# Whole copies of the first products by ScalarE, later net steps, and a values' product in halves

## What was changed

The values' product goes out as two parts of 375 queries per row, one every second round, in place of four parts of 187 or 188, one every round. ScalarE copies both halves of H from PSUM to SBUF (one buffer in place of two), and VectorE multiplies from SBUF in the following round. ScalarE also copies the routed second products (`copy_y`) that VectorE copied before; the shared ones stay on VectorE. `tanh` stands after the exponential of a later round, not of the same one. The first and second bf16 parts of the projections move to rounds of their own, and projection tiles, row scatters (five groups, not four), the row additions (seven steps, not four), the placing tile and the reading of the first two experts' numbers move to other rounds. The slot of H is now free for TensorE when ScalarE's copy is done (`h1_copied`).

```diff
-PV_COLS = ((0, 188), (188, 375), (375, 563), (563, 750))
+PV_COLS = ((0, 375), (375, 750))
+PV_AT = {k: (k - PV_FROM - 1) // 2 for k in range(PV_FROM + 1, TILES, 2)}
-PRE_AFTER = {2: (0, 1), 8: (2,), 10: (3,), 12: (4,), 14: (5,), 16: (6,), 18: (7,), 20: (8,)}
+PRE_AFTER = {2: (0,), 5: (1,), 9: (2,), 11: (3,), 13: (4,), 15: (5,), 17: (6,), 19: (7,), 21: (8,)}
-PLACE_AFTER = 7
+PLACE_AFTER = 8
-ADD_AT = (2, 3, 5, 6)
+ADD_AT = {0: (0, 2), 1: (2, 3), 2: (3, 5), 3: (5, 7), 5: (7, 9), 6: (9, 11), 7: (11, 12)}
 # what frees a slot
             if kind == "H":
-                return [(hh_ready, U * (b + tile[2]) + k + 1)]
+                return [(h1_copied, U * (b + tile[2]) + k + 1)]
 # ScalarE
+                if tile[0] == "X" and tile[2] is not None and tile[2] >= SH:
+                    copy_y(b + tile[3], tile[2], s)
...
-                    while late:
-                        tanh(*late.pop())
+                    while late and late[0][2] != k:
+                        tanh(*late.pop()[:2])
+                    if ("P", 0, 2) in tiles and k in PRE_SECOND:
+                        second_part(b + 2, PRE_SECOND[k])
+                    if ("P", 0, 2) in tiles and k in PRE_FIRST:
+                        first_part(b + 2, PRE_FIRST[k])
...
-                wait(act, hh_ready, n - 1)
-                nc.scalar.activation(h1s[0:r, n % 2, 0:w, :], ps[0:r, 2 * s:2 * s + w, 0:2 * I], ACT.Identity,
-                                     scale=wsc[0:r, 8:9]).then_inc(h1_copied, 1)
+                wait(act, hh_ready, n)
+                nc.scalar.activation(h1s[0:r, 0:w, :], ps[0:r, 2 * s:2 * s + w, 0:4 * I], ACT.Identity,
+                                     scale=wsc[0:r, 6:7]).then_inc(h1_copied, 1)
...
+            def copy_y(m, u, s):
+                n, w = 2 * (u - SH), tiles_of(u)
+                act.wait_ge(yt_done, U * m + u + 1)
+                if u == SH:
+                    act.wait_ge(parts_stored, 64 * min(m + 4, B))
+                    wait(act, y_added, m)
+                src = ps[:, 2 * s + 1, 0:w * E].rearrange("p (t e) -> p t e", e=E)
+                nc.scalar.activation(ybuf[:, n:n + w, :], src, ACT.Copy).then_inc(yt_moved, 1)
 # VectorE
+                    if kind in "AB" and open_nets and open_nets[0][2] != k:
+                        m, u, _ = open_nets.pop()
+                        swiglu(m, u)
+                        open_gates.append((m, u, k))
...
-                V_.tensor_tensor(hh[0:r, 0:w, :], ps[0:r, 2 * s:2 * s + w, 2 * I:4 * I], h1s[0:r, n % 2, 0:w, :], op=MUL).then_inc(hh_ready, 1)
+                V_.tensor_tensor(hh[0:r, 0:w, :], h1s[0:r, 0:w, 2 * I:4 * I], h1s[0:r, 0:w, 0:2 * I], op=MUL).then_inc(hh_ready, 1)
 # TensorE
-                    if kind == ("A" if ("A", k) in tiles else "B") and k > PV_FROM:
-                        if k == PV_FROM + 1:
-                            pv_parts(b, g, (0,))
-                        pv_parts(b, g, (k - PV_FROM,))
-                pv_parts(b, g, range(TILES - PV_FROM, PV_LAST[0]))
+                    last = kind == ("A" if ("A", k) in tiles else "B")
+                    if pending is not None and last and k < 2:
+                        pv_parts(*pending, (PV_LAST[k],))
+                    if last and k in PV_AT:
+                        pv_parts(b, g, (PV_AT[k],))
+                pv_parts(b, g, range(len(PV_AT), PV_LAST[0]))
```

More of the change, by code:

```diff
@@ L58 @@
 NPRE, NPREP = 9, 4
-PRE_AFTER = {2: (0, 1), 8: (2,), 10: (3,), 12: (4,), 14: (5,), 16: (6,), 18: (7,), 20: (8,)}
-PRE_RESTS = {k + 1: tiles[0] - 2 for k, tiles in PRE_AFTER.items() if 2 <= tiles[0] < 6}
+PRE_AFTER = {2: (0,), 5: (1,), 9: (2,), 11: (3,), 13: (4,), 15: (5,), 17: (6,), 19: (7,), 21: (8,)}
+PRE_FIRST, PRE_RESTS, PRE_SECOND = ({k + d: tiles[0] - 2 for k, tiles in PRE_AFTER.items() if 2 <= tiles[0] < 6} for d in (1, 2, 3))
 PREP_AFTER = {13: (0,), 14: (1,), 18: (2,), 20: (3,)}
-PLACE_AFTER = 7
+PLACE_AFTER = 8
 APPLY_AT, HIGH_AT = 10, 16
-ADD_AT = (2, 3, 5, 6)
+ADD_AT = {0: (0, 2), 1: (2, 3), 2: (3, 5), 3: (5, 7), 5: (7, 9), 6: (9, 11), 7: (11, 12)}
 def net_tiles(section, routed=True, shared=True):
@@ L237, in build @@
         xTs = sb("xTs", [128, 2, 2 * ROW], fp16)
-        h1s = sb("h1s", [128, 2, 2, 2 * I], fp32)
+        h1s = sb("h1s", [128, 2, 4 * I], fp32)
         hh = sb("hh", [128, 2, 2 * I], fp32)
@@ L360, in build @@
             sem(n) for n in ("h_done", "h1_copied", "hh_ready", "xg_ready", "tanh_ready", "gg_ready", "gg_turned", "ggT_ready"))
-        yt_done, yt_moved, yt_stored, yt_gathered = (sem(n) for n in ("yt_done", "yt_moved", "yt_stored", "yt_gathered"))
+        yt_done, yt_moved, yt_added, yt_stored, yt_gathered = (sem(n) for n in ("yt_done", "yt_moved", "yt_added", "yt_stored", "yt_gathered"))
         bias_split, bias_placed, ch_place, ch_sum, ch_gate = (sem(n) for n in ("bias_split", "bias_placed", "ch_place", "ch_sum", "ch_gate"))
@@ L411, in tile_read @@
                 return ([(rowsT_ready, (U - SH) * m + k - SH + 1)] if k is not None else []) + (
-                    [(yt_moved, U * m + y + 1)] if y is not None else [])
+                    [] if y is None else [(yt_added, SH * m + y + 1)] if y < SH else [(yt_moved, (U - SH) * m + y - SH + 1)])
             m = b + tile[2]
@@ L557, in store_rows @@
                 w = min(2, NT - n)
-                sp.wait_ge(yt_moved, U * m + u + 1)
+                sp.wait_ge(yt_moved, (U - SH) * m + r + 1)
                 dst = ys_dram[m % 2][TT * n:TT * (n + w), :].rearrange("(t p) e -> p t e", p=TT)
@@ L785, in scatter_rows @@
                         pool.wait_ge(rows_zeroed, 16 * 8)
-                for n in range(J // 2 * part, J // 2 * part + J // 2):
+                for n in range(2 * part + 2 if part > 0 else 0, 2 * part + 4):
                     P_.indirect_dma_start(
@@ L839, in body @@
                         third_part(b + 2, part)
+                if b >= 1:
+                    scatter_rows(b - 1, 4)
                 add_attention(b, 1)
@@ L855, in _ @@
             route(B - 1)
-            for part in range(4):
+            for part in range(5):
                 scatter_rows(B - 1, part)
@@ L904, in pre_tile @@
                     nc.scalar.activation(halves(rest[0:rows, t % 2, :]), slot(s, rows), ACT.Copy).then_inc(raw_ready, 1)
[L905 to L911, removed]
                 else:
@@ L919, in pre_tile, with first_part @@
                     nc.scalar.activation(dst, src, ACT.Copy).then_inc(v_ready, 1)
+            def first_part(m, t):
+                rows = 128 if t % 2 == 0 else E - 128
+                if t == 0:
+                    wait(act, parts_stored, 64 * m)
+                    wait(act, y_added, m - 3)
+                    if m == 0:
+                        act.wait_ge(bias_placed, 16 * 24)
+                act.wait_ge(raw_ready, 4 * m + t + 1)
+                nc.scalar.activation(parts[0:rows, t, 0, :], rest[0:rows, t % 2, :], ACT.Copy).then_inc(part1_ready, 1)
             def second_part(m, t):
@@ L975, in _, with net_tile @@
             late = []
-            def net_tile(tile, b, s):
+            def net_tile(tile, b, s, k):
                 if tile[0] == "H":
                     copy_h1(b + tile[2], tile[1], s)
+                    late.append((b + tile[2], tile[1], k))
                 if tile[0] == "G":
@@ L984, in net_tile @@
                     copy_rowsT(b + tile[3], tile[1], s)
-                while late and tile[0] != "H":
-                    tanh(*late.pop())
-                if tile[0] == "H":
-                    late.append((b + tile[2], tile[1]))
+                if tile[0] == "X" and tile[2] is not None and tile[2] >= SH:
+                    copy_y(b + tile[3], tile[2], s)
             def att(b, g, tiles):
+                now = 0
                 for tile, s in in_slot(tiles):
                     k = tile[1]
+                    if tile[0] in "AMB":
+                        now = k
                     if tile[0] in "HGX":
-                        net_tile(tile, b, s)
+                        net_tile(tile, b, s, now)
                     if ("F", 0) in tiles and tile[0] == "B":
@@ L1004, in att @@
                         pre_tile(b + tile[2], k, s)
-                        if 3 <= k < 7:
-                            second_part(b + tile[2], k - 3)
                     if tile[0] == "F" and k < 2:
@@ L1050, in _ @@
                     pre_tile(tile[2], tile[1], s)
+                    if 2 <= tile[1] < 6:
+                        first_part(tile[2], tile[1] - 2)
                     if 3 <= tile[1] < 7:
@@ L1062, in _ @@
                     if tile[0] in "HGX":
-                        net_tile(tile, B, s)
+                        net_tile(tile, B, s, None)
+                    while late and tile[0] != "H":
+                        tanh(*late.pop()[:2])
                     if tile[0] == "F" and tile[1] < 2:
@@ L1067, in _ @@
                         copy_logits(B - 1, s)
-                    if tile[0] == "F":
-                        while late:
```

(59 more changed lines are left out.)

## What the kernel has to compute

```python
h = tok(x)                                    # frames, |rfft|^2, mel, log, dct, projection
n = layernorm(h)
q, k, v = (split_heads(n @ V_i @ U_i + bias_i) for i in "QKV")
h = h + softmax((q @ M_U) @ (M_V @ k.T) * scale) @ v
n = layernorm(h)
# of 8 experts each row goes to 2; one shared net sees all rows
swiglu(h) = min(xg, 7) * sigmoid(1.702 * xg) * (clip(xl, -7, 7) + 1)    # xg, xl: even and odd columns
net(n) = swiglu((n @ W1 + B1) * (n @ W3 + B3)) @ W2 + B2
out = h + sum_of_2_experts(gate * net_e(n)) + net_shared(n)
```

## Baseline

| what | value |
|---|---|
| median of 3 runs | 3314.35 us (3308.41 to 3318.76) |
| profiled execution, its own time | 3316.34 us |
| its span | 3314.6 us |
| TensorE (PE) busy | 2821.0 us, 85% |
| TensorE weight load (PEld) busy | 1540.2 us, 46% |
| VectorE (DVE) busy | 1981.0 us, 60% |
| ScalarE (ACT) busy | 1663.5 us, 50% |
| GpSimd (POOL) busy | 1173.2 us, 35% |
| VectorE maxima (L1215), 1152 times | 1070.5 us |
| ScalarE exponentials (L1016), 1152 times | 905.2 us |
| values' product (L1467, big,V), 9216 matmuls | 624.9 us |

### Its profile

One profiled execution on the slowest core, in us unless ns is written; L12 is line 12 of the kernel. 1 busy time (PEld: TensorE's weight loads), 2 busy tenths in 40 slices (PEclk: granted clock), 3 DMA queues, 4 the chain that ended last, 5 costly groups with the idle time before them and its releaser, 6 DMA issues.

```text
span 3314.6 us, 56852 instructions
## 1 busy us (share of the span) xinstructions
PE 2821.0 (85%) x20625; PEld 1540.2 (46%) x20625; DVE 1981.0 (60%) x3916; ACT 1663.5 (50%) x2547; POOL 1173.2 (35%) x1528
## 2 busy tenths in 40 slices
PE   3976998989998998989898999899898989998724
PEld 2543544545454554545444544445454545454412
DVE  3324675666666676766666666756666666657323
ACT  1112665646555555656564555546565655455512
POOL 2153124251616243442516152432425160605151
PEclk8566999989899989999899989989999999788857
DMA  6325234242342333332423323332424324331212
GB/s 167 107 79 97 66 54 106 57 110 61 70 110 66 98 79 103 71 109 56 113 59 85 90 64 99 77 102 61 110 63 113 63 64 108 68 77 49 62 33 81
DMA packets 379501, 274.18 MB, mean 83 GB/s; under 512 B 211713, under 2 KB 359377, under 8 KB 379233
## 3 DMA queue, kind: packets, MB, share of 16 engines
q1 hardware_dynamic: 331934, 214.55, 27.4%
q0 software_dynamic: 46400, 55.54, 6.4%
q10 hardware_dynamic: 898, 0.47, 0.1%
HBM read 154.42 MB, written 114.74 MB: 81 GB/s over the span
## 4 chain that ended last, share of the span: by engine, by line
PE 45%; DVE 20%; POOL 13%; issue 9%; ACT 8%; DMA 3%; SPq 3%; DVEq 0%; POOLq 0%; ACTq 0%
PE ps L1467 42%; DVE negm L1215 8%; POOL parts L795 4%; ACT big L1016 2%; ACT h1s L1034 2%; DVE hh L1370 2%; DMA ys_scratch<-parts 1%; ACT hx L950 1%; DVE hh L1372 1%; DVE gg L1383 1%; DVE ga L1381 1%; DVE st L1160 1%; POOL xs_scratch L787 1%; SPq L454 1%; PE ps L1729 1%
## 5 line engine op out<-in xcount | busy, mean ns | idle before, releaser
L1215 DVE TENSOR_REDUCE negm<-ps 125x1 f32<-125x750 f32 x1152 | 1070.5, 933 | 537.4 <-PE ps L1467 533.8
L1016 ACT ACTIVATE big<-ps 125x750 f32<-125x750 f32 x1152 | 905.2, 791 | 548.8 <-PE ps L1467 547.3
L1467 PE MATMUL ps<-ks,qs 96*125 96x375 bf16 x2304 | 628.4, 357 | 179.7 <-DVE negm L1215 106.8
L1467 PE MATMUL ps<-qs,ks 99*125 99x375 bf16 x2304 | 629.4, 356 | 23.6 <-DVE negm L1215 14.6
L1467 PE MATMUL ps<-big,V 125*32 125x188 f32 (+1 forms) x9216 | 624.9, 349 | 0.2
L1467 PEld LDWEIGHTS ps<-ks,qs 96*125 96x125 bf16 x2304 | 266.6, 143 | 402.8 <-DVE negm L1215 175.7
L1467 PEld LDWEIGHTS ps<-qs,ks 99*125 99x125 bf16 x2304 | 254.9, 141 | 318.2 <-issue 220.2
L689 POOL TENSOR_TENSOR h0t<-h0t,onrm 125x384 f32<-125x384 f32 x48 | 48.5, 1011 | 997.7 <-DVE onrm L1246 997.7
L1370 DVE TENSOR_TENSOR hh<-ps,h1s 128x384 f32<-128x384 f32 (+2 forms) x208 | 112.8, 542 | 422.2 <-ACT h1s L1034 422.0
L1034 ACT ACTIVATE h1s<-ps,wsc 128x384 f32<-128x384 f32 (+2 forms) x208 | 118.5, 570 | 458.6 <-PE ps L1467 458.6
L1467 PEld LDWEIGHTS ps<-big,V 125*32 125x32 f32 x9216 | 192.5, 111 | 326.1 <-issue 309.7
(11 more groups left out here) (225 smaller groups left out, 3892.4 us busy)
## 6 DMA issues: line engine op xcount, KB each, us to landing
hx<-xs_scratch SPq DMA_DIRECT2D x48, 768.0 KB, 5.0
ys_scratch<-parts SPq DMA_DIRECT2D x144, 192.0 KB, 2.0
qs<-qk_scratch SPq DMA_DIRECT2D x288, 93.8 KB, 3.7
ks<-qk_scratch SPq DMA_DIRECT2D x288, 93.8 KB, 4.4
qk_scratch<-parts SPq DMA_DIRECT2D x32, 562.5 KB, 8.6
h_scratch<-h0t SPq DMA_DIRECT2D x16, 562.5 KB
hn<-h_scratch SPq DMA_DIRECT2D x16, 562.5 KB
h0t<-h_scratch SPq DMA_DIRECT2D x16, 562.5 KB
```

Of the source, the lines that this page charges most:

```text
L1016: nc.scalar.activation(halves(probs[:, i % 2, h, :]), slot(s, TP), ACT.Exp).then_inc(exp_done, 1)
L1215: V_.tensor_reduce(negm[:, n:n + 1], slot(s, TP), axis=AX.XY, op=MAX, negate=True).then_inc(max_done, 1)
L1467: return nc.tensor.matmul(o, l, r, start=start, stop=stop)
```

## Timing with the edit

Change in run time: +3.0%.

The kernel after takes 3404.64 us (median of 4 runs, 3392.13 to 3424.34), against 3311.38 us for the kernel before, run beside it. The ratio is 1.0299, with a 95% interval of 1.0227 to 1.0371: slower by 3%.

A forecast was written before the change was run, and what follows sets the result against it. The prediction took TensorE, 85% busy, to bound the attention rounds. It summed 3314 - 75 (values' product) - 65 (later net steps) + 45 (ScalarE's added work) to about 3220 us, range 3130 to 3315 us.

The forecast's parts named there:

- The step that failed: Net steps on VectorE: multiplying a round later from SBUF removes half of TensorE's 112.8 us maxima waits; with ends, about 65 us.
- VectorE's 1.86 us ahead of the multiplication: VectorE's net steps: it stands 1.86 us waiting for ScalarE's copy while a finished score tile lies unread behind it.
- The wide products: TensorE's values' product: half as many, twice as wide; 0.21 us saved per pair, 120 us at most, 75 us counted.
- an estimate of 0.90 us: Values' product on TensorE: guessed cost of a double product, between 0.52 and 1.04 us, part of 0.52 us being operand switching.
- this return: Attention rounds without a product: slots come round sooner, so some of the at most 120 us returns as waits, leaving 75 us.
- ScalarE's longer order: ScalarE, between exponentials: about 1 us more per routed unit, a third showing over 160 units, about 45 us lost.
- The rival that the prediction named: Routed rounds: ScalarE frees the slots, its whole 1 us delays TensorE at 160 units, about 3385 us; slower overall 0.14.

## Looking back

### Why the prediction was wrong

**The main cause, which the prediction did not have.** The change let VectorE multiply a unit's halves one round later, and left the tile that turns the gate product two rounds behind the first products. From the start of ScalarE's copy to the end of the gate product it then takes 5.47 us in a routed unit (the median between 600 and 3000 us; 5.94 us in one unit read closely), where it took 3.73 us, and TensorE, in order, stands at the turning tile: 281.7 us over the span, 18.2 us before. With the net steps alone put back into their own round the kernel took 3293.81 us in place of 3404.64 us, 1.0015 times the kernel before. With the delay kept (median 5.47 us again) and only the turning tile of the routed units moved about one tile later it took 3239.51 us, 0.988 of the kernel before in its own set of runs. The length of the chain and the place of its consumer in TensorE's order are together the cause: mending either one removes the loss.

The chain of waits of the kernel after, one unit between 1545 and 1551 us (start, duration, what): it runs through VectorE from the maximum to the gate product, and then through TensorE.

```profile
1545.55 0.04 DVE negm L1235
1545.58 0.82 issue
1546.40 0.56 DVE hh L1390
...
1547.41 0.28 DVE negm L1235
...
1548.18 0.36 DVE ga L1401
...
1548.56 0.37 DVE gg L1403
...
1549.06 0.40 PE ps L1776 x2
1549.46 2.27 PE ps L1485 x14
```

The Trainium skill, "TensorE: Matmul & The Clock Gate", section "Architectural detail: the array is 16× 32×32, not 1× 128×128", calls the queues of ScalarE and VectorE strict first-in, first-out. The trace agrees: in one unit VectorE idled 4.44 us ahead of a maximum, the last 1 us of it with the copied halves lying ready.

**The step that failed: a multiplication one round later lets half of TensorE's waits for the maxima go, a gain of 65 us.** The direction was right and the size too small: over the span they fell by 104.3 us (127.0 to 22.7), and stay low, at 27.4 us, with the turning tile later. The step failed because it took the delay as free. It counted what VectorE no longer waits for, and not who waits for VectorE's result: it never followed the unit on to the turning tile, whose place the diff does not touch. That missing term was +263.5 us of waits at the turning tile. The prediction also misread its row: of VectorE's 1.86 us ahead of the multiplication, 1.24 us passed before ScalarE's copy began, while TensorE was still writing the unit's first products, and no finished score tile A lay unread then (VectorE had read the last one by 1501.49, and the next was written from 1504.08).

**TensorE's clock.** The granted clock fell after such waits. The view by stretches of 2 us of the kernel after (length; busy time of PE, PEld, DVE, ACT, POOL; granted clock; DMA), and the starts of two matmuls of a unit's first products (H) ahead of these waits and of the same two behind them:

```profile
1506.00:1508.00 2.00, 1.61 (x12) 0.38 (x11) 1.93 (x13) 1.13 (x3) 0.63 (x1) 1.00 0.60 132
1508.00:1510.00 2.00, 1.07 (x5) 0.83 (x6) 0.75 (x3) 0.82 (x2) 1.92 (x3) 0.70 0.93 321
1510.00:1512.00 2.00, 2.00 (x8) 0.96 (x7) 0.94 (x1) 0.00 (x0) 1.99 (x3) 0.50 0.11 39
```

```profile
1502.16 0.33 PE L1485 MATMUL ps<-wAl,xTs 128*128 x1
...
1502.32 0.33 PE L1485 MATMUL ps<-wBh,xTs 128*128 x1
...
1510.63 0.52 PE L1485 MATMUL ps<-wAl,xTs 128*128 x1
...
1510.95 0.52 PE L1485 MATMUL ps<-wBh,xTs 128*128 x1
```

TensorE had waited 0.85 us for a result copy and 1.32 us at the turning tile; then the granted clock was 0.50, its lower level of 1.2 GHz, and the first products started 0.32 us apart instead of 0.16 us at 2.4 GHz. The Trainium skill, in the same page under "HAM oscillation — how this bites in real kernels", describes a TensorE that is throttled again in each wait for its input, so that the next group begins cold. The trace agrees with that pattern, which repeats from unit to unit (0.50 again at 1520 to 1522 and 1530 to 1532 us), though the waits there are for DMA and longer than these.

How much the clock is worth here stays open. Over 600 to 3000 us the granted clock was 0.93 after and 0.94 before, so the two kernels differ by about 1% in it, against 3% in time: the clock can be a part of the loss and not the whole. With the net steps put back it was 0.96, and TensorE's busy time for the same 16,017 matmuls 2655.2 us in place of 2706.2 us, 51 us of the 113 us between the two spans; but with the gate product alone ahead of the maximum it was 0.93 again, and the busy time 2750.1 us. So the busy time does not follow the clock alone. Nor does the lower level need waits close by to last: in the kernel before it held for 54 us, of which TensorE was busy for 53.04 us.

```profile
2866.00:2920.00 54.00, 53.04 (x295) 22.80 (x295) 27.99 (x48) 19.12 (x24) 20.53 (x28) 0.50 0.40 93
```

**The wide products: at most 120 us, counted as 75 us.** The price lay on the safe side, 0.77 us against an estimate of 0.90 us; the reason given for it, switching between kinds of operands, no run shows. The sum behind it was off: by its own rows a double product at 0.90 us takes 0.14 us from a pair of rounds (2.64 to 2.50 us, or 81 us over 576 pairs), not 0.21 us, and at the measured 0.77 us it takes 0.27 us. TensorE's busy time did fall, by 119.4 us in the kernel before with only the wide products. But the 75 us failed too: that kernel took 1.0023 times the kernel before (0.9985 to 1.0061), so none of it reached the end. TensorE's idle time rose by 100.5 us, 58 us of it in waits for maxima (127.0 to 141.2 us), exponentials (49.6 to 69.2 us) and ScalarE's copies of the turned rows (9.5 to 33.9 us). The prediction named this return and sized it at 45 us.

**ScalarE's longer order, +45 us.** In the kernel after it is small, as forecast: TensorE's waits for ScalarE's copies of the routed second products are 26.3 us. With the net steps put back in their own round these waits are 76.5 us, so a kernel that does not stand at the turning tile pays more for them. The rival that the prediction named, ScalarE holding the slots at 3385 us (its own terms, 3314 - 75 + 160, make 3399 us), came near the measured time by luck and for a wrong reason: with those copies put back on VectorE the kernel took 3462.23 us, 1.0544 times the kernel before, so ScalarE's copy relieves the chain that costs.

**What the sum shows.** All of the change but the delay comes out level with the kernel before (1.0015, 0.9977 to 1.0053), where the prediction's other two terms, -75 and +45 us, made a gain of 30 us. The runs do not split this further between the wide products, ScalarE's copies and the moved rounds of the other tiles.

### What to carry to other kernels

When a step of a chain between in-order engines is moved later, follow its result to the engine that takes it, and move that engine's place too; here a change with a delay of one round lost 3% with the consumer left where it was, and gained 1.2% with the consumer one tile later. Without the delay the same change gained nothing, so the delay can be worth having once its consumer has moved; a later turning tile without the delay was not run. Work taken off an engine that is 85% busy shows in the time only if the buffers it runs through come free as early as it now asks for them; count on nothing until the releases are checked. The granted clock can fall after a wait, but read it in both kernels before counting it as a cost: here it was 0.94 before and 0.93 after.

### What was not expected of the hardware

The granted clock fell to its half after waits of 0.85 and 1.32 us close together; TensorE was busy 3.83 of the 6 us from 1504 to 1510. And in the kernel before it stayed at its half from 2866 to 2920 us, with TensorE busy 53.04 of these 54 us; what held it there is not shown. Also, a product over four heads side by side with 375 columns in fp32 takes TensorE 0.77 us from start to next start, where one with 188 columns takes 0.46 to 0.52 us: less than double, so a part of each product's time does not scale with its columns. And VectorE's product of the halves took the same with one operand in PSUM (0.56 us) as with both in SBUF (0.55 us).
